# Cross-attention with one PSUM bank for projections, three for turned probabilities, one head more of lead, and sorting transfers issued by GpSimd

## The chip, the cores and the metric

The kernel runs on one NeuronCore of a Trainium2 chip. The metric is device time of one execution in microseconds (us), lower is better. The engines are PE (TensorE: matmuls and transposes), DVE (VectorE), ACT (ScalarE), POOL (GpSimd) and SP (SyncE, which here only issues transfers). "PEq", "SPq" and "ACTq" in rows are those engines' queues.

## What is computed

A decoder of several layers: a Mamba block, a cross-attention, a mixture of experts, a minimal GRU, a delay attention and a soft mixture of experts, each added to x. The change touches the cross-attention alone, which the reference defines so:

```
q = x @ Wq + bq;  k, v = split(context @ Wkv + bkv)      # 16 batches, 16 heads of 16
q = _larope(q, Lq);  k = _larope(k, Lk)                  # rotary turn; Lq = 112, Lk = 375
scores = einsum("bhqd,bhkd->bhqk", q, k) * SCALE
scores = where(context_mask[:, None, None, :], scores, -inf)
out = einsum("bhqk,bhkd->bhqd", softmax(scores), v)
return out.reshape(B, Lq, H * hd) @ Wo + bo
```

## The kernel before

All engines run their own instruction lists and meet at semaphores. `cross_attention` works batch by batch (b = 0 to 15, all unrolled), and within a batch in 16 steps, one for each head. `batch(b, s)` of each engine says what it does in step h; `ahead(b, s, n, step)` calls `step` for head n of batch b, or for head n - 16 of batch b + 1. Heads pass through five stations:

- PE `scores` (L1592): a bf16 matmul of 112x375 into one of three banks `xattn_s_ps`, in step h for head h + 6;
- DVE `bias_scores` (L1703): mask and row minimum, head h + 4;
- ACT `exponentiate` (L1786): head h + 3;
- PE `turn_probs` (L1602): three transposes into one of two banks `xattn_pt_ps`, head h + 2;
- `copy_probs` out of that bank, head h + 1, by ACT (L1792) for nine heads and by DVE (L1709) for seven; every fourth step PE multiplies four heads by the values (`weigh`, L1618) into `xattn_o_ps`.

Between these, each step carries a piece of the projections. In batch b, PE projects the keys of batch b + 2 (`keys`, L1571) and the values of batch b + 1 (`values`, L1582), both into the two banks of `xattn_kv_ps`. DVE turns the keys (`rotate_keys`, L1691), POOL sums them (L1517, L1518), and ACT and POOL take turns to cut them into three bf16 parts (`cast_keys` L1781, n = 0, 1, 2, in the steps of `CAST_AT`; `lessen_keys` L1523). SP stores each part to DRAM as soon as it is cast (`store_parts`, L1444) and, in `load_keys` (L1474), loads them back in another order of rows as `xattn_ks`, four transfers of 1.5 MB together; two of the four need all three parts. `scores` of head 0 of batch b + 2 waits for all four (`ks_loaded`). So the keys of batch b + 2 have the time from step 14 of batch b, where their last part is cast, to step 10 of batch b + 1, where PE in its order reaches the first score that needs them.

SP's list in a batch is: `move_sums(b - 1)` (L1483: four transfers of 56 KB that sort the weighed sums into `value_sum` and `power_sum`, after ACT's `copy_sums` L1797 of step 1), `load_queries(b + 2)` (L1463, after all scores of batch b), `store_parts`, `load_keys`, and in batches 0 to 2 `store_queries` (L1454). DVE inverts the power sums in step 12 (`invert`, L1714), POOL scales (L1542). In batches 0 to 2 POOL also turns query groups (L1533 to L1537) and ACT casts them (L1817, steps 7, 11, 14). ACT issues the load of the next context (L1434) in front of its last copy of values, step 15.

## Time and profile before

| | before |
|---|---|
| runs shown (3) | 2064.53, 2083.47, 3394.13 us; median 2083.47 |
| the profiled execution | 2058.31 us, its span 2056.5 us |
| PE, DVE, ACT, POOL busy, share of the span | 86%, 69%, 51%, 49% |
| cross-attention's 16 batches | from 529 to 822 us of the span |

The times of the profile are microseconds from the start of the span. A row of an engine gives its start, its length, the line of the kernel, the operation, output<-input, and in brackets how long the engine had been idle and what ended the wait.

### The profile page before, as it was taken

Reading aid. Unit: us, or ns where it says so; the run is one execution under the profiler, and the core shown is the slowest. Engines: PE = TensorE matmul, PEld = TensorE weight load, DVE = VectorE, ACT = ScalarE, POOL = GpSimd, SP = SyncE. Lnnn points to the kernel's source line nnn. Section 1 sums busy time; section 2 is a strip of 40 time slices with the busy share of each in tenths; the row PEclk is TensorE's granted clock in tenths of the full one; section 3 lists DMA queues with packets and bytes.
Section 4 is the critical chain, followed back from the end, with each engine's and each line's share of the span. In section 5 each row is a group of like instructions: output and inputs, shape, how many; then the busy total and the mean of one; then the engine's idle time right before and its main releaser. Section 6 shows DMA issues by size and latency. Waiting matters only on the chain. (4 is left out here: it accounts for less than half of the span.)

```text
span 2056.5 us, 33436 instructions
## 1 busy us (share of the span) xinstructions
PE 1775.7 (86%) x11006; PEld 1108.7 (54%) x11006; DVE 1419.7 (69%) x2635; ACT 1047.7 (51%) x1948; POOL 1004.8 (49%) x756
## 2 busy tenths in 40 slices
PE   7957888879889999787888888888689989999799
PEld 4334444445667777444444444444554656665699
DVE  6778999993578888486555655554565348787893
ACT  4776667651788888336554555555323131114342
POOL 1279989881652231036566666665000009764342
PEclk9989999999999999899999998989899999999899
DMA  2034444324687774411546544633940044334640
GB/s 70 4 117 135 135 122 140 121 92 108 147 180 184 182 187 108 124 41 31 174 148 199 187 145 146 201 90 73 295 134 0 1 137 145 113 138 146 224 139 17
DMA packets 147377, 261.12 MB, mean 127 GB/s; under 512 B 39877, under 2 KB 104038, under 8 KB 144534
## 3 DMA queue, kind: packets, MB, share of 16 engines
q1 hardware_dynamic: 129846, 216.22, 35.9%
q0 software_dynamic: 13824, 37.77, 6.1%
q10 hardware_dynamic: 3536, 4.99, 0.9%
q8 instruction: 90, 1.47, 0.3%
q14 instruction: 81, 0.66, 0.1%
HBM read 205.82 MB, written 49.44 MB: 124 GB/s over the span
## 5 line engine op out<-in xcount | busy, mean ns | idle before, releaser
L3128 POOL DMA_INDIRECT moe_y<-ahead,moe_where x144 | 162.0, 1125 | 137.3 <-DVE ahead L3261 106.8
L3191 PE MATMUL moe_up_ps<-moe_w_tile,ahead 128*64 128x352 f32 x1152 | 213.1, 518 | 3.7 <-ACT moe_w_tile L3335 2.6
L2335 POOL TENSOR_TENSOR soft_power<-soft_logit,soft_high 128x1024 f32<-128x1024 f32 x28 | 66.2, 2364 | 290.8 <-DVE soft_high L2409 290.4
L3335 ACT ACTIVATE moe_w_tile<-moe_w 128x1216 f32 x144 | 175.6, 1220 | 23.7 <-issue 19.8
L3122 POOL DMA_INDIRECT ahead<-moe_tok,moe_where x144 | 144.0, 1000 | 56.9 <-issue 42.7
L1786 ACT ACTIVATE xattn_prob<-xattn_sm,xattn_least 112x375 f32<-112x375 f32 x256 | 151.0, 605 | 28.6 <-DVE xattn_least L1703 27.5
L1023 POOL TENSOR_TENSOR mamba_x_state<-mamba_x_state,mamba_cx_all 128x896 f32<-128x896 f32 x64 | 133.8, 2091 | 25.5 <-DVE mamba_x_state L1081 25.5
L1017 POOL TENSOR_TENSOR xn<-mamba_u,mamba_b_all 128x896 f32<-128x896 f32 x64 | 133.7, 2092 | 14.5 <-DMA mamba_b_all<-mamba_b 14.5
L3191 PEld LDWEIGHTS moe_up_ps<-moe_w_tile,ahead 128*64 128x64 f32 x1152 | 84.9, 152 | 102.9 <-issue 91.7
L1703 DVE CUSTOM_DVE_ANT_0 xattn_sm<-xattn_s_ps,wide 112x375 f32<-112x375 f32 x256 | 130.3, 540 | 13.0 <-PE xattn_s_ps L1592 9.7
L1602 PE MATMUL xattn_pt_ps<-ident,xattn_prob 112*125 112x112 f32 x768 | 128.1, 276 | 5.9 <-ACT xattn_pt L1792 3.5
L1602 PEld LDWEIGHTS xattn_pt_ps<-ident,xattn_prob 112*125 112x125 f32 x768 | 115.1, 190 | 32.8 <-issue 13.7
L1081 DVE TENSOR_TENSOR_SCAN mamba_x_state<-xn,mamba_x_in 128x896 f32<-128x896 f32 x64 | 128.7, 2011 | 4.1 <-PE mamba_x_in L1116 4.1
L3255 DVE TENSOR_TENSOR moe_hid<-ahead,moe_up_ps 128x176 f32<-128x176 f32 x144 | 45.8, 333 | 121.3 <-ACT ahead L3341 93.3
L1121 PE MATMUL mamba_y<-mamba_x_state,ident 128*128 128x448 f32 x256 | 108.4, 546 | 19.8 <-POOL mamba_x_state L1023 19.8
L980 ACT ACTIVATE mamba_scaled<-wide,mamba_b_turned 128x256 f32<-128x256 f32 x224 | 96.2, 498 | 46.1 <-PE mamba_x_in L1116 45.2
L3112 DVE COPY moe_w_tile<-moe_w 128x1216 f32 x144 | 109.2, 801 | 11.8 <-issue 11.8
L1121 PE MATMUL mamba_y<-ahead_small,ident 128*128 128x448 f32 x256 | 106.8, 540 | 0.0
L2359 PE MATMUL soft_lg<-soft_phi,xn 128*128 128x512 f32 x224 | 102.4, 600 | 4.4 <-PEq L365 4.4
L2444 ACT ACTIVATE soft_power<-soft_power 128x1024 f32<-128x1024 f32 x28 | 29.7, 1059 | 149.0 <-POOL soft_power L2335 149.0
L2370 PE MATMUL soft_mix<-soft_tok,soft_share 128*128 128x256 f32 x448 | 101.2, 380 | 2.5 <-POOL soft_share L2340 1.3
L1116 PE MATMUL mamba_x_in<-ident,mamba_scaled 128*128 128x128 f32 x448 | 61.5, 277 | 47.7 <-ACT mamba_scaled L980 33.2
(458 smaller groups left out, 4281.8 us busy)
## 6 DMA issues: line engine op xcount, KB each, us to landing
moe_w<-moe_w SPq DMA_DIRECT2D x64, 480.0 KB
soft_w<-soft_w SPq DMA_DIRECT2D x16, 1024.0 KB, 6.5
mamba_b_all<-mamba_b SPq DMA_DIRECT2D x32, 448.0 KB
mamba_cx_all<-mamba_c SPq DMA_DIRECT2D x32, 448.0 KB, 3.9
mamba_cy_all<-mamba_c SPq DMA_DIRECT2D x32, 448.0 KB, 4.9
moe_w_tile<-moe_y SPq DMA_DIRECT2D x14, 1024.0 KB, 7.5
soft_logits<-soft_logit SPq DMA_DIRECT2D x28, 512.0 KB, 2.6
soft_logit<-soft_logits SPq DMA_DIRECT2D x14, 1024.0 KB, 5.2
```

Source lines behind the costliest of these rows:

```text
L1017: pool.tensor_tensor(y_in[:, j % 2], u[:, c0 + j % 2, tok], b_all[:, n % 2], ALU.mult).then_inc(y_fed, 1)
L1023: pool.tensor_tensor(x_state[:, j % 2], x_state[:, j % 2], cx_all[:, n % 2], ALU.mult).then_inc(x_read, 1)
L1081: dve.tensor_tensor_scan(x_state[:, j % 2], x_decay[:, j % 2], x_in[:, 0:HW], 0.0, ALU.mult, ALU.add).then_inc(x_scanned, 1)
L1121: mm = pe.matmul(y[:, j % 2, w, 0:CW], g.ident[:], src[:, j % 2, w * CW:(w + 1) * CW], start=False, stop=False, skip_group_check=True)
L1602: mm = pe.transpose(turned_probs(h)[:, c], prob[:, h % RING, c * KC:(c + 1) * KC], g.ident[0:L, 0:L])
L1703: dve.tensor_tensor_reduce(sm[:, h % RING], s_ps[0:L, (NHEAD * b + h) % S_RING, 0:S2], mask[:, s], -SCALE, BIG, ALU.add, ALU.min, least[:, ...
L1786: act.activation(prob[:, h % RING], sm[:, h % RING], ACT.Exp, bias=least[:, s, h:h + 1], scale=-1.0).then_inc(p_ready, 1)
L3112: copy(w_tile[:, s, i, n:n + 1].rearrange("p a m -> p (a m)"), w[:, ds(e & (RING - 1), 1)].rearrange("p a m -> p (a m)")).then_inc(w_place ...
L3122: pool.indirect_dma_start(xg[:, 2 * s + i], None, tok_dram, bass.IndirectOffsetOnAxis(ap=where[:, 0, t:t + 1], axis=0)).then_inc(gathered[ ...
L3128: pool.indirect_dma_start(y_dram, bass.IndirectOffsetOnAxis(ap=where[:, 1, t:t + 1], axis=0), y_sb[:, 2 * s + i], None).then_inc(y_stored[ ...
L3191: mm = pe.matmul(up_ps[n * HALF:(n + 1) * HALF, i, 0:2 * I], xT[:, s % 2, at:at + HALF], w_tile[:, s, i, n, h * 2 * I:(h + 1) * 2 * I], st ...
L3335: place_weights = weight_placer(act, 0, lambda to, src: act.activation(to, src, ACT.Copy))
```

## The change

- `kv_ps` goes from two banks to one. The two halves of the keys now share it in turn, so PE waits for DVE to have read the first half (`k_half_read`) before it projects the second; the values of chunks 0 and 1 share it side by side, and chunk 2 waits until ACT has copied both.
- `pt_ps` goes from two banks to three (`T_RING`).
- Scores, biasing, exponentials and turned probabilities each run one head further ahead (h + 7, h + 5, h + 4, h + 3). `copy_probs` and `weigh` stay where they were.
- Steps: keys 0, 1, 2, 4 become 1, 2, 5, 6; turning 2, 3, 5, 6 becomes 3, 4, 7, 8; casts 8, 12, 14 become 10, 13, 15; values 8 to 13 become 9, 10, 11, 12, 14, 15. ACT's three copies of values become one of 512 columns in step 13 and one of 256 in step 0 of the next batch. The load of a given context moves from step 15 of one batch to step 5 of the next, six steps later. The inversion is split in halves, steps 11 and 13.
- `move_sums` moves from SP to POOL, at the head of POOL's list of a batch.

```diff
         q_kept, q_turned = k.sem("xattn_q_kept"), k.sem("xattn_q_turned")
+        k_half_read = k.sem("xattn_k_first_half_read")
...
         CK = S2 // KC
-        RING, PT_RING, S_RING = 4, 8, 3
+        RING, PT_RING, S_RING, T_RING = 4, 8, 3, 3
...
             value_sum, power_sum = view(g.region_small, 2 * QUADS * L, [P, 2, DH, L]), view(g.region_small, 2 * (QUADS + DH) * L, [P, 2, DH, L])
-            kv_ps = k.ps(c2, "xattn_kv_ps", [P, 2, 512])
+            kv_ps = k.ps(c2, "xattn_kv_ps", [P, 512])
             s_ps = k.ps(c2, "xattn_s_ps", [P, S_RING, 512])
-            pt_ps = k.ps(c2, "xattn_pt_ps", [P, 2, 512])
+            pt_ps = k.ps(c2, "xattn_pt_ps", [P, T_RING, 512])
...
-            KEYS_AT, ROTATE_AT, CAST_AT = (0, 1, 2, 4), (2, 3, 5, 6), (8, 12, 14)
-            VALUES_AT, COPY_VALUES_AT = (8, 9, 10, 11, 12, 13), (11, 13, 15)
+            KEYS_AT, ROTATE_AT, CAST_AT = (1, 2, 5, 6), (3, 4, 7, 8), (10, 13, 15)
+            VALUES_AT, COPY_TWO_AT, COPY_LAST_AT = (9, 10, 11, 12, 14, 15), 13, 0
+            CONTEXT_AT, INVERT_AT = 5, (11, 13)
...
-            def turned_probs(n):
-                return pt_ps[0:KC, n % 2, 0:CK * L].rearrange("p (c l) -> p c l", l=L)
+            def turned_probs(b, n):
+                return pt_ps[0:KC, (NHEAD * b + n) % T_RING, 0:CK * L].rearrange("p (c l) -> p c l", l=L)
...
             def value_ps(c):
-                return kv_ps[0:KC, c % 2, c // 2 * D:(c // 2 + 1) * D]
+                return kv_ps[0:KC, c % 2 * D:(c % 2 + 1) * D]
...
-                def move_sums(b, s):
-                    sp.wait_ge(o_copied, b + 1)
-                    wait(sp, o_scaled, b - 1)
-                    after_wait(sp, g)
-                    for e, to in enumerate((value_sum, power_sum)):
-                        for n in range(2):
-                            sp.dma_start(to[n * HALF:(n + 1) * HALF, s], o_sb[e::2, s, n::2]).then_inc(o_moved[s], 16)
...
                         sp.wait_ge(q_stored[1], 16 * 2 * BPC)
-                    if b > 0:
-                        move_sums(b - 1, (b - 1) % 2)
...
                         store_queries(OTHERS + 1 + b)
-                for b in range(B - 3, B):
-                    move_sums(b, b % 2)
...
+                def move_sums(b, s):
+                    pool.wait_ge(o_copied, b + 1)
+                    wait(pool, o_scaled, b - 1)
+                    for e, to in enumerate((value_sum, power_sum)):
+                        for n in range(2):
+                            pool.dma_start(to[n * HALF:(n + 1) * HALF, s], o_sb[e::2, s, n::2]).then_inc(o_moved[s], 16)
...
-                    pool.wait_ge(inverted, b + 1)
+                    pool.wait_ge(inverted, DH * (b + 1))
...
                 for b in range(B - 2):
+                    if b > 0:
+                        move_sums(b - 1, (b - 1) % 2)
...
                 for b in range(B - 3, B):
+                    move_sums(b, b % 2)
...
                         wait(pe, k_read, b)
-                    mm = pe.matmul(kv_ps[:, m, 0:S2], w_kv[:, h, m * P:(m + 1) * P], context_of(b)[:, h], start=(h == 0), stop=(h == DH - 1))
+                    if m == 1 and h == 0:
+                        pe.wait_ge(k_half_read, b)
+                    mm = pe.matmul(kv_ps[:, 0:S2], w_kv[:, h, m * P:(m + 1) * P], context_of(b)[:, h], start=(h == 0), stop=(h == DH - 1))
...
-                        pe.wait_ge(v_read, CK * b + 1)
+                        pe.wait_ge(v_read, CK * b + 2)
...
-                    if h >= 2:
-                        pe.wait_ge(*copies(b, h - 2))
+                    if h >= T_RING:
+                        pe.wait_ge(*copies(b, h - T_RING))
                     elif precedes(b):
-                        pe.wait_ge(*copies(b - 1, h - 2 + NHEAD))
+                        pe.wait_ge(*copies(b - 1, h - T_RING + NHEAD))
                     for c in range(CK):
-                        mm = pe.transpose(turned_probs(h)[:, c], prob[:, h % RING, c * KC:(c + 1) * KC], g.ident[0:L, 0:L])
+                        mm = pe.transpose(turned_probs(b, h)[:, c], prob[:, h % RING, c * KC:(c + 1) * KC], g.ident[0:L, 0:L])
...
                     for h in range(NHEAD):
-                        ahead(b, s, h + 6, scores)
-                        ahead(b, s, h + 2, turn_probs)
+                        ahead(b, s, h + 7, scores)
+                        ahead(b, s, h + 3, turn_probs)
...
                 pe.wait_ge(q_kept, 3)
-                for h in range(6):
+                for h in range(7):
                     scores(0, 0, h)
-                for h in range(2):
+                for h in range(3):
...
                     table = (k_cos, k_sin, k_sin, k_cos)[n]
-                    product = dve.scalar_tensor_tensor(turn[:, n], kv_ps[:, m, 0:S2], bk[:, m:m + 1], table, ALU.add, ALU.mult)
+                    product = dve.scalar_tensor_tensor(turn[:, n], kv_ps[:, 0:S2], bk[:, m:m + 1], table, ALU.add, ALU.mult)
+                    if n == 1:
+                        product.then_inc(k_half_read, 1)
...
                     dve.wait_ge(t_ready, NHEAD * b + h + 1)
-                    dve.tensor_copy(pt[:, h % PT_RING], turned_probs(h)).then_inc(pt_ready[0], 1)
-                def invert(b, s):
-                    dve.wait_ge(o_moved[s], 16 * 4 * (b // 2 + 1))
-                    dve.reciprocal(power_sum[:, s], power_sum[:, s]).then_inc(inverted, 1)
+                    dve.tensor_copy(pt[:, h % PT_RING], turned_probs(b, h)).then_inc(pt_ready[0], 1)
+                def invert(b, s, m):
+                    if m == 0:
+                        dve.wait_ge(o_moved[s], 16 * 4 * (b // 2 + 1))
+                    dve.reciprocal(power_sum[:, s, m], power_sum[:, s, m]).then_inc(inverted, 1)
...
                     for h in range(NHEAD):
-                        ahead(b, s, h + 4, bias_scores)
+                        ahead(b, s, h + 5, bias_scores)
...
                             ahead(b, s, h + 1, copy_probs)
-                        if h == 12 and precedes(b):
-                            invert(b - 1, 1 - s)
+                        if h in INVERT_AT and precedes(b):
+                            invert(b - 1, 1 - s, INVERT_AT.index(h))
...
                     dve.scalar_tensor_tensor(bo_centred[:, m:m + 1], bo[:, m:m + 1], bo_mean[:, 0:1], bias_ps[:, 2 + m:3 + m], ALU.subtract, ALU.add)
-                for h in range(4):
+                for h in range(5):
...
                 batches(dve, batch)
-                invert(B - 1, 1)
+                for m in range(DH):
+                    invert(B - 1, 1, m)
...
             def _(act):
-                def copy_values(b, s, c):
-                    if c == 0:
-                        wait(act, pv_done, QUADS * (b - 1))
-                    act.wait_ge(v_ready, CK * b + c + 1)
-                    if c == CK - 1 and follows(b, 3):
-                        load_context(act, b + 3)
-                    act.activation(v[:, s, c, :, 0::2], value_ps(c).rearrange("p (h d) -> p h d", d=HD), ACT.Copy).then_inc(v_read, 1)
+                def copy_two_values(b, s):
+                    wait(act, pv_done, QUADS * (b - 1))
+                    act.wait_ge(v_ready, CK * b + 2)
+                    act.activation(v[:, s, 0:2, :, 0::2], kv_ps[0:KC, 0:2 * D].rearrange("p (c h d) -> p c h d", c=2, d=HD), ACT.Copy).then_inc(v_read, 2)
+                def copy_last_values(b, s):
+                    act.wait_ge(v_ready, CK * (b + 1))
+                    act.activation(v[:, s, 2, :, 0::2], value_ps(2).rearrange("p (h d) -> p h d", d=HD), ACT.Copy).then_inc(v_read, 1)
...
                     act.wait_ge(t_ready, NHEAD * b + h + 1)
-                    act.activation(pt[:, h % PT_RING], turned_probs(h), ACT.Copy).then_inc(pt_ready[1], 1)
+                    act.activation(pt[:, h % PT_RING], turned_probs(b, h), ACT.Copy).then_inc(pt_ready[1], 1)
...
                     for h in range(NHEAD):
-                        ahead(b, s, h + 3, exponentiate)
+                        ahead(b, s, h + 4, exponentiate)
...
                             copy_sums(b - 1, 1 - s)
+                        if h == CONTEXT_AT and follows(b, 3):
+                            act.wait_ge(v_ready, CK * (b + 1))
+                            load_context(act, b + 3)
...
                             cast_keys(b + 2, CAST_AT.index(h))
-                        if follows(b) and h in COPY_VALUES_AT:
-                            copy_values(b + 1, 1 - s, COPY_VALUES_AT.index(h))
+                        if follows(b) and h == COPY_TWO_AT:
+                            copy_two_values(b + 1, 1 - s)
+                        if precedes(b) and h == COPY_LAST_AT:
+                            copy_last_values(b, s)
...
                 act.wait_ge(v_filled, 1)
                 cast_queries(OTHERS, 2)
-                for h in range(3):
+                for h in range(4):
...
```

ACT, one batch after the first three, from the second cast of the keys to what follows the last one. `xattn_prob` is the exponential of a head, `xattn_pt` a copy of turned probabilities, `xattn_part` a cast of the keys, `xattn_v` a copy of values, `ahead_small<-xattn_o_ps` the copy of the sums. Before:

```order
L1781 ACTIVATE xattn_part<-xattn_key 128x750
L1786 ACTIVATE xattn_prob<-xattn_sm,xattn_least 112x375
L1772 ACTIVATE xattn_v<-xattn_kv_ps 125x256
L1786 ACTIVATE xattn_prob<-xattn_sm,xattn_least 112x375
L1792 ACTIVATE xattn_pt<-xattn_pt_ps 125x336
L1781 ACTIVATE xattn_part<-xattn_key 128x750
L1786 ACTIVATE xattn_prob<-xattn_sm,xattn_least 112x375
L1434 DMA ahead<-ctxT 128x2x375
L1772 ACTIVATE xattn_v<-xattn_kv_ps 125x256
```

After, the same stretch:

```order
L1788 ACTIVATE xattn_part<-xattn_key 128x750
L1775 ACTIVATE xattn_v<-xattn_kv_ps 125x512
L1793 ACTIVATE xattn_prob<-xattn_sm,xattn_least 112x375
L1799 ACTIVATE xattn_pt<-xattn_pt_ps 125x336
L1793 ACTIVATE xattn_prob<-xattn_sm,xattn_least 112x375
L1788 ACTIVATE xattn_part<-xattn_key 128x750
L1793 ACTIVATE xattn_prob<-xattn_sm,xattn_least 112x375
L1799 ACTIVATE xattn_pt<-xattn_pt_ps 125x336
L1779 ACTIVATE xattn_v<-xattn_kv_ps 125x256
L1793 ACTIVATE xattn_prob<-xattn_sm,xattn_least 112x375
L1804 ACTIVATE ahead_small<-xattn_o_ps 128x448
L1793 ACTIVATE xattn_prob<-xattn_sm,xattn_least 112x375
```

Between the last two casts there is now a 512-column copy of values in place of one of 256; the last cast stands behind the exponential of head 19 (head 3 of the next batch) in place of head 17, and the context load no longer follows it but stands in step 5 of the next batch.

SP, from the stores of the key parts of one batch to the query loads for the next. `ahead_small<-ahead_small` are the four sorting transfers. Before:

```order
L1444 DMA xattn_k_parts<-xattn_part 128x2x375 x3
L1474 DMA xattn_ks<-xattn_k_parts 16x6000
L1474 DMA xattn_ks<-xattn_k_parts 32x6000
L1474 DMA xattn_ks<-xattn_k_parts 48x6000
L1474 DMA xattn_ks<-xattn_k_parts 32x6000
L1483 DMA ahead_small<-ahead_small 64x2x112 x4
L1463 DMA xattn_qs<-xattn_q_parts 48x1792 x2
L1463 DMA xattn_qs<-xattn_q_parts 32x1792
```

After:

```order
L1446 DMA xattn_k_parts<-xattn_part 128x2x375 x3
L1476 DMA xattn_ks<-xattn_k_parts 16x6000
L1476 DMA xattn_ks<-xattn_k_parts 32x6000
L1476 DMA xattn_ks<-xattn_k_parts 48x6000
L1476 DMA xattn_ks<-xattn_k_parts 32x6000
L1465 DMA xattn_qs<-xattn_q_parts 48x1792 x2
L1465 DMA xattn_qs<-xattn_q_parts 32x1792
```

The sorting transfers are gone from between the key loads and the query loads.

POOL, from the last scaling ahead of batch 2's turning of queries on (batch 1 has the same order). `wide<-wide,ahead` x4 is the turning of a query group. Before:

```order
L1542 TENSOR_TENSOR wide<-ahead_small 128x2x112
L1533 TENSOR_TENSOR wide<-wide,ahead 128x448 x4
L1536 TENSOR_TENSOR wide<-wide 128x448
L1537 TENSOR_TENSOR wide<-wide 128x448
L1517 TENSOR_TENSOR xattn_key<-xattn_turn 128x375
L1518 TENSOR_TENSOR xattn_key<-xattn_turn 128x375
L1527 TENSOR_TENSOR wide<-wide,xattn_q_part 128x896
L1523 TENSOR_TENSOR xattn_key<-xattn_key,xattn_part 128x750
```

After:

```order
L1539 TENSOR_TENSOR wide<-ahead_small 128x2x112
L1534 DMA ahead_small<-ahead_small 64x2x112 x4
L1522 TENSOR_TENSOR wide<-wide,ahead 128x448 x4
L1525 TENSOR_TENSOR wide<-wide 128x448
L1526 TENSOR_TENSOR wide<-wide 128x448
L1506 TENSOR_TENSOR xattn_key<-xattn_turn 128x375
L1507 TENSOR_TENSOR xattn_key<-xattn_turn 128x375
L1516 TENSOR_TENSOR wide<-wide,xattn_q_part 128x896
```

The four transfers stand ahead of the turning of the queries and of the sum of the keys.

## Rows read from the trace of the kernel before

**Rows 1.** Windows: us, busy time by engine (instructions), granted PE clock, DMA share, GB/s

```profile
529.00:820.00 291.00, 269.24 (x2792) 207.40 (x2792) 228.86 (x704) 245.74 (x510) 106.40 (x94) 0.98 0.73 170
```

**Rows 2.** Timeline, PE: start us, us, row; first scores of batches 5, 9, 10, 15

```profile
628.26 0.32 PE L1592 MATMUL xattn_s_ps<-xattn_ks,xattn_qs 128*112 128x375 bf16 x1
...
699.81 0.37 PE L1592 MATMUL xattn_s_ps<-xattn_ks,xattn_qs 128*112 128x375 bf16 x1 [1.21 <-DMA xattn_ks<-xattn_k_parts]
...
716.80 0.32 PE L1592 MATMUL xattn_s_ps<-xattn_ks,xattn_qs 128*112 128x375 bf16 x1
...
805.45 0.37 PE L1592 MATMUL xattn_s_ps<-xattn_ks,xattn_qs 128*112 128x375 bf16 x1 [1.57 <-DMA xattn_ks<-xattn_k_parts]
```

**Rows 3.** Timeline, ACT: last cast of the keys of batch 10, context load

```profile
704.96 0.82 ACT L1781 ACTIVATE xattn_part<-xattn_key 128x750 bf16<-128x750 f32 x1
705.02 0.37 ACTq L1434 DMA_DIRECT2D ahead<-ctxT  x1
```

**Rows 4.** Windows: one key pass in its two parts, and the sum of six such parts

```profile
699.80:705.80 6.00, 5.99 (x60) 4.92 (x64) 4.98 (x14) 4.75 (x11) 2.32 (x3) 1.00 0.41 105
705.80:716.80 11.00, 10.79 (x125) 8.40 (x123) 9.41 (x31) 9.24 (x20) 1.73 (x3) 1.00 0.91 214
...
sum 53.40, PE 50.93 PEld 39.66 DVE 44.28 ACT 45.90 POOL 16.23; mean PE 8.49 PEld 6.61 DVE 7.38 ACT 7.65 POOL 2.71
```

**Rows 5.** Waits from 535 to 815 us: total, times, longest

```profile
DVE xattn_pt L1709 <- PE xattn_pt_ps L1602: 37.2, 48, 2.7
...
DVE ahead_small L1714 <- DMA ahead_small<-ahead_small: 4.6, 3, 2.6
```

**Rows 6.** Timeline: steps of PE with values, the weighing, two exponentials

```profile
701.34 0.78 PE L1618 MATMUL xattn_o_ps<-xattn_pt,xattn_v 125*32 125x112 f32 x24
...
702.59 0.32 PE L1592 MATMUL xattn_s_ps<-xattn_ks,xattn_qs 128*112 128x375 bf16 x1
...
703.51 0.32 PE L1592 MATMUL xattn_s_ps<-xattn_ks,xattn_qs 128*112 128x375 bf16 x1
...
716.56 1.10 ACT L1786 ACTIVATE xattn_prob<-xattn_sm,xattn_least 112x375 f32<-112x375 f32 x2
```

**Rows 7.** Groups by line, 535 to 815 us: busy us, mean ns, idle before

```profile
L1792 ACT ACTIVATE xattn_pt<-xattn_pt_ps 125x336 f32<-125x336 f32 x137 | 60.2, 440 | 13.4 <-PE xattn_pt_ps L1602 13.4
...
L1781 ACT ACTIVATE xattn_part<-xattn_key 128x750 bf16<-128x750 f32 x42 | 34.6, 825 | 3.0 <-POOL xattn_key L1518 3.0
...
L1772 ACT ACTIVATE xattn_v<-xattn_kv_ps 125x256 f32<-125x256 f32 x45 | 17.7, 393 | 0.0
```

**Rows 8.** DMA issues, 640 to 800 us: KB each, median us to landing

```profile
xattn_ks<-xattn_k_parts SPq DMA_DIRECT2D x19, 375.0 KB, 5.9
...
ahead_small<-ahead_small SPq DMA_DIRECT2D x38, 56.0 KB, 5.5
ahead<-ctxT ACTq DMA_DIRECT2D x5, 375.0 KB, 3.9
```

**Rows 9.** Timeline, SP: sorting transfers and the query loads behind them

```profile
710.80 2.58 SPq L1483 DMA_DIRECT2D ahead_small<-ahead_small  x4
716.29 1.98 SPq L1463 DMA_DIRECT2D xattn_qs<-xattn_q_parts  x3
```

**Rows 10.** The page's costliest groups: the only transfers that POOL issues

```profile
L3122 POOL DMA_INDIRECT ahead<-moe_tok,moe_where x144 | 144.0, 1000 | 56.9 <-issue 42.7
```

**Rows 11.** Timeline, batch 1: POOL turns queries, ACT copies sums and casts queries

```profile
552.41 4.43 POOL L1533 TENSOR_TENSOR wide<-wide,ahead 128x448 f32<-128x448 f32 x4
...
556.38 0.55 ACT L1797 ACTIVATE ahead_small<-xattn_o_ps 128x448 f32<-128x448 f32 x1
...
562.75 0.94 ACT L1817 ACTIVATE xattn_q_part<-wide 128x896 bf16<-128x896 f32 x1
```

**Rows 12.** Windows: a stretch in which PE stalls, and the next

```profile
570.80:574.20 3.40, 1.72 (x13) 1.13 (x16) 3.40 (x13) 2.60 (x6) 3.40 (x4) 0.97 0.68 142
574.20:577.60 3.40, 3.40 (x31) 2.50 (x32) 0.99 (x5) 3.00 (x7) 3.32 (x4) 0.53 1.02 259
```

5 lines of the change are left out of this document (2 added, 3 removed).

## The prediction

> **What bounds the kernel now.** I read the windows over the cross-attention first. Its 291 us hold 269.24 us of busy PE [rows 1], so all engine idleness that the change could win back is at most some 22 us, 1% of the kernel. Only a loss can be larger than that.
>
> Next I looked at where PE starts the first score of each batch. Four such starts stand in [rows 2], batches 5, 9, 10 and 15. From 628.26 to 805.45 are ten batches, 17.7 us each. I call one of them a key pass. Two of the rows end a wait of 1.21 and 1.57 us for `xattn_ks`, the four key loads.
>
> The timeline says how such a pass is built. Batch 9 starts at 699.81 [rows 2]. The last cast of the keys of batch 10 ends at 704.96 + 0.82 = 705.78 [rows 3], 5.97 us later. Batch 10 starts at 716.80, 11.02 us after that. The reader should see a ring: first score, then four heads later the last cast, then store, load and the next first score. Its first part is engine work, its second part is transfers. The windows of the two parts [rows 4] show it: DMA share 0.41 in the first, 0.91 at 214 GB/s in the second. The transfer part is close to full. PE has little idleness in both (5.99 of 6.00, 10.79 of 11.00 us), so engines and ring are nearly balanced, and a longer ring shows at once.
>
> Last the waits [rows 5]: DVE waits 37.2 us for turned probabilities. That is what the change goes at, but it is not what starts a batch.
>
> **The lead.** With scores of head h + 7, the first score that needs the new keys stands in PE's step 9, where it was step 10. The last cast moves from ACT's step 14 to 15. The cast is therefore behind the exponential of head 19 where it was behind head 17, and the keys are wanted one step sooner: twelve steps between them become ten. Walk from the first score, time 0. PE does steps 9 to 12, four steps with a score, three transposes and a value matmul, 0.92 us each (702.59 to 703.51), and one weighing of 0.78 us [rows 6], so the second chunk of values is ready at about 4 x 0.92 + 0.78 = 4.5 us. Only then can ACT make its copy of 512 columns in step 13, since both chunks are in one copy. 256 columns take 0.393 us and 336 take 0.440 [rows 7], so I take 0.6. Behind it ACT does exponential 18 (0.55, half of 1.10 [rows 6]), a copy (0.44), exponential 19 (0.55) and the cast (0.825) [rows 7]: 4.5 + 0.1 for the signal + 0.6 + 0.55 + 0.44 + 0.55 + 0.83 = 7.6 us. Before it is 5.97, so **+1.6 us a pass**. The bounds are +0.5, if the values never hold ACT back, and +3.0, if PE runs part of it at half clock.
>
> **The third bank** gives the copies one step more between transposes and copy. The 37.2 us of DVE will shrink. I count nothing for it, because DVE then waits for the next score instead. The work that hides it is the transfer part of the ring, and if that cover were gone it would be worth what PE's idleness is, 53.40 - 50.93 = 2.5 us in three passes [rows 4], 0.8 us a pass.
>
> **One bank for projections** adds waits to PE's list: the second half of the keys in step 5 waits for DVE's step 4, values chunk 2 in step 14 for ACT's copy in step 13, the next keys in step 1 for ACT's step 0. Behind them in PE's list stand scores and transposes. In my walk each of them is released within 0.1 to 0.2 us of when PE comes to it, and PE has by then more slack than that before the next key wait. Zero, bounds 0 and +0.5 a pass (in the +3.0 above).
>
> **The sorting transfers.** On SP they take 2.58 us of issue, from 710.80 to 713.38, and SP's next transfer starts at 716.29 [rows 9], as it waits for scores. So SP gains nothing in a late pass. Before, they are issued behind the key loads and move behind them. Now POOL issues them as soon as the sums are copied, in step 1, that is some 3 us after the last cast and in the middle of the nearly full transfer part. They are 4 x 56 KB [rows 8], 0.229 MB, which at 214 GB/s [rows 4] is 1.07 us. I take **+0.8 us a pass**, bounds 0 (they slip between) and 1.1. The context load is issued today at 705.02, just ahead of the last cast's end [rows 3]. It moves to six steps later, still in the transfer part. The same bytes in the same part: zero. Its bounds are -0.8 (the store gets through sooner) and +1.8 (375 KB at 214 GB/s [rows 8], now wholly among the loads where today it may fill a gap ahead of them).
>
> What POOL pays to issue one, no row shows for this kind. SP pays 2.58/4 = 0.65 us [rows 9], POOL's indirect transfers 1.0 us each [rows 10]. I take 1.0, being POOL's own, 4.0 us for four. In late passes POOL idles over that. In batches 1 and 2 it does not: POOL starts to turn queries at 552.41, now it must wait for the copy of the sums (556.38 + 0.55) and issue, so it starts at 560.9, 8.5 us later. It finishes some 6.7 us after its start (4.43 us and two more operations of half that together), near 567.6, and ACT's cast in step 7, which ran at 562.75 [rows 11], stalls some 5 us with all exponentials behind it. A part of that replaces the key wait: **+4 us each in batches 1 and 2**, bounds +1.5 and +7.
>
> The Trainium skill, page DMA: Bandwidth & Descriptors, section Anatomy of one DMA, gives a fixed cost near 2.0 us for one transfer issued by GpSimd. If POOL were held for all of it, the two batches would cost 8 us together more; the sum here goes by the rows.
>
> What SP's relief does win is early: DVE waited three times, 4.6 us in all, for the sorted sums [rows 5], which stood behind the query stores on SP. **-4.6 us**, bounds 0 and -6.
>
> **The ends.** The last batch has one more step after its first score, and the last sums are sorted by POOL with nothing to hide it: +1 us, bounds 0 and +3. **The clock.** From 570.80 PE is busy 1.72 of 3.40 us, and the next 3.40 us are granted 0.53, near the level of 1.2 GHz [rows 12]. A pass longer by 2.4 us means a PE stall of about 3 us ahead of each first score, so such drops will come more often, right where the walk above is PE's. +3 us for all, bounds 0 and +14.
>
> **The sum.** Ten passes of +2.4 are +24. The four passes before them: two of +2.4, two of +4, less 4.6, are +8.2. Ends +1, clock +3: +36. The profiled execution is 2058.3 us, so 2094. That execution is 6 us under the lowest and 25 us under the median of the runs shown, 2083.47; I stay with the profile's own time and leave the rest to the range.
>
> **Rivals.**
> - The losses add up: the clock drops in most passes and the context load delays the keys by half its bound. A pass then costs +3.0 + 1.1 + 0.9 = +5.0, and ten passes, 8 for the early ones and the end make some +60: 2118. For it speak the near full transfer part and [rows 12]; against it that PE's stall may fall short of what lowers the clock. It decides against the forecast from about +2.8 us a pass.
> - Hidden: SP's relief and the smoother copies cancel the longer ring, because ACT gets ahead while PE stalls. The walk then shows 6.5 us instead of 7.6 and the sums slip between: +0.5 x 10 + 4 = +9, 2067. By the Trainium skill, same page, section Issuing engines are not separate DMA queues, another issuing engine saves only the time to issue, as the transfers share the same DMA engines. By that rule the move to POOL can give no transfer time.
> - Faster: the first score to last cast takes under 5.5 us and the transfers stay at 11 us, since nothing of ACT's list is late in truth. Then PE's idleness goes, 0.8 x 10, and the 4.6 us: -13, 2045. For it speaks DVE's 37.2 us; against it that all that work lies outside the ring. It decides from a ring below 17 us. It would still not be 2%.
>
> **How the numbers follow.** About 2%, 41 us, is what a measurement of this kernel can tell from no change. Forecast (+15 to +41): 0.47. Losses add up (+41 to +80): 0.30. Hidden (-5 to +15): 0.15. Faster: 0.08, of which 0.02 beyond 2%. So faster 0.02, same 0.68, slower 0.30. The range leaves out the faster case and the end of the losses: 2063 to 2128.
>
> **What would show it.** In the profile after: first scores 19 to 21 us apart; 7 to 8 us from first score to last cast; the key wait of PE several times larger in total; DVE's wait for transposes smaller; sorting transfers on POOL inside the transfer part; ACT's cast of queries near 568 in batch 1. The prediction is wrong if passes stay below 18.5 us, or if the last cast comes within 6.5 us.

## The result, and the profile after

Median of ten runs each: 2119.94 us after (2113.17 to 2125.76) and 2061.79 us before, ratio 1.0272 with a 95% interval of 1.0241 to 1.0303. (The ratios here and below are not the quotients of the two medians, from which they differ by up to 0.002.) The change makes the kernel slower, by more than 2%. The profiled execution takes 2121.39 us, its span is 2119.6 us; that of before had 2056.5, so 63.1 us are to be found. (One run of before took 3394.13 us; it is left out of the ratio.)

First the ten key passes, from the first score of batch 5 to that of batch 15, as windows with the columns of [rows 1]. Before:

```profile
628.30:805.40 177.10, 167.90 (x1793) 130.39 (x1791) 145.59 (x448) 153.97 (x325) 52.30 (x48) 1.00 0.74 177
```

After:

```profile
646.50:861.00 214.50, 184.53 (x1793) 146.41 (x1793) 151.67 (x456) 153.15 (x309) 75.36 (x88) 0.90 0.64 146
```

PE has the same 1793 matmuls, but is busy 16.6 us longer, with a granted clock of 0.90 where it was 1.00, and idle for 30.0 us where it was idle for 9.2. Both add up to the 37.4 us that ten passes are longer. The traffic falls from 177 to 146 GB/s: the bytes are the same, only spread over more time.

The first scores, which answer to [rows 2] (timeline, PE):

```profile
646.51 0.56 PE L1595 MATMUL xattn_s_ps<-xattn_ks,xattn_qs 128*112 128x375 bf16 x1 [4.08 <-DMA xattn_ks<-xattn_k_parts]
...
732.09 0.56 PE L1595 MATMUL xattn_s_ps<-xattn_ks,xattn_qs 128*112 128x375 bf16 x1 [3.58 <-DMA xattn_ks<-xattn_k_parts]
...
753.57 0.37 PE L1595 MATMUL xattn_s_ps<-xattn_ks,xattn_qs 128*112 128x375 bf16 x1 [1.92 <-DMA xattn_ks<-xattn_k_parts]
...
860.95 0.56 PE L1595 MATMUL xattn_s_ps<-xattn_ks,xattn_qs 128*112 128x375 bf16 x1 [3.89 <-DMA xattn_ks<-xattn_k_parts]
```

A pass takes (860.95 - 646.51) / 10 = 21.4 us, where it took 17.7. The score itself tells the second half of the story: 0.32 us long with no wait before [rows 2], 0.56 us behind the stalls of 3.58 to 4.08 us shown, where the clock is low already. Behind the stall of 1.92 us the clock falls a little later. Of the ten passes one escapes up to its last cast, that of batch 6, with the shortest stall (timeline, PE: its first score, and the third one behind that of 753.57):

```profile
667.59 0.37 PE L1595 MATMUL xattn_s_ps<-xattn_ks,xattn_qs 128*112 128x375 bf16 x1 [1.41 <-DMA xattn_ks<-xattn_k_parts]
...
756.22 0.52 PE L1595 MATMUL xattn_s_ps<-xattn_ks,xattn_qs 128*112 128x375 bf16 x1
```

The pass that the prediction walked through, batch 9 to 10, in parts; the second and third row together answer to the first of [rows 4], the last to its second:

```profile
730.00:732.10 2.10, 0.01 (x1) 0.01 (x1) 0.30 (x1) 1.33 (x2) 1.16 (x2) 0.68 1.10 282
732.10:737.60 5.50, 5.50 (x36) 4.69 (x40) 3.42 (x10) 2.27 (x4) 1.24 (x2) 0.50 0.25 61
737.60:742.30 4.70, 4.65 (x58) 3.61 (x50) 3.61 (x11) 2.71 (x6) 1.42 (x2) 1.00 0.15 44
742.30:753.60 11.30, 9.38 (x103) 7.19 (x95) 8.47 (x27) 9.47 (x21) 4.12 (x6) 1.00 0.91 189
```

PE stalls for the keys, and the first 5.5 us of work behind the stall are granted 0.50, 1.2 GHz. It does its steps 9 and 10, from 732.09 on, at 1.8 us each, and one step at 0.92 us when the clock is back (timeline, PE):

```profile
733.93 0.52 PE L1595 MATMUL xattn_s_ps<-xattn_ks,xattn_qs 128*112 128x375 bf16 x1
...
735.73 0.52 PE L1595 MATMUL xattn_s_ps<-xattn_ks,xattn_qs 128*112 128x375 bf16 x1
...
738.39 0.32 PE L1595 MATMUL xattn_s_ps<-xattn_ks,xattn_qs 128*112 128x375 bf16 x1
...
739.31 0.32 PE L1595 MATMUL xattn_s_ps<-xattn_ks,xattn_qs 128*112 128x375 bf16 x1
```

ACT waits for the values of those steps, and the order of the walk follows (timeline, ACT; answers to [rows 3]):

```profile
739.59 0.64 ACT L1775 ACTIVATE xattn_v<-xattn_kv_ps 125x512 f32<-125x512 f32 x1 [2.77 <-PE xattn_kv_ps L1585]
740.11 0.60 ACT L1793 ACTIVATE xattn_prob<-xattn_sm,xattn_least 112x375 f32<-112x375 f32 x1
740.60 0.44 ACT L1799 ACTIVATE xattn_pt<-xattn_pt_ps 125x336 f32<-125x336 f32 x1
740.93 0.61 ACT L1793 ACTIVATE xattn_prob<-xattn_sm,xattn_least 112x375 f32<-112x375 f32 x1
741.44 0.83 ACT L1788 ACTIVATE xattn_part<-xattn_key 128x750 bf16<-128x750 f32 x1
```

The last cast ends at 742.27, 10.2 us after the first score, where it was 5.97.

The waits from 529 to 865 us (answer to [rows 5]; total, times, longest):

```profile
DVE xattn_sm L1708 <- PE xattn_s_ps L1595: 58.7, 29, 9.7
...
PE xattn_s_ps L1595 <- DMA xattn_ks<-xattn_k_parts: 34.6, 12, 4.4
ACT xattn_v L1775 <- PE xattn_kv_ps L1585: 26.4, 14, 2.9
...
DVE xattn_turn L1694 <- PE xattn_kv_ps L1574: 22.5, 28, 1.1
...
ACT xattn_q_part L1824 <- POOL wide L1526: 9.3, 2, 4.8
...
DVE xattn_pt L1714 <- PE xattn_pt_ps L1605: 3.4, 6, 0.8
```

What the third bank was to take away is gone: 37.2 us have become 3.4, and DVE's wait for sorted sums is no longer listed. In their place DVE waits for the next scores and PE for keys.

**Where the 63.1 us lie**, from first scores as above: ten passes +37; batches 1 to 2, 2 to 3, 3 to 4 and 4 to 5 +7.1, +2.6, +1.8 and -0.3; batch 0 to 1 -0.3; the last sixteen scores +4.0; ahead of the first score +7.3, of which 4.3 in the prologue; behind the last score +3.6.

The other runs say which of the outer parts belong to the change. The prologue, from PE's first query projection to the first score, takes 25.2 to 25.5 us in the kernel before and the five made from it, and 29.5 to 29.8 us in the changed kernel and the seven made from it. The 3.0 us ahead of it don't belong to the change: the first query projection starts at 503.76 in the profile of before and at 504.7 to 507.3 in the five made from it, and the code up to there is the same. From the last score to the output projection it is 12.3 us before and 17.8 us after. In between, POOL's last scaling is over and PE still waits (timelines, POOL and PE; before, then after):

```profile
830.42 0.66 POOL L1542 TENSOR_TENSOR wide<-ahead_small 128x224 f32<-128x224 f32 x1 [6.97 <-DVE ahead_small L1714]
831.43 1.08 PE L1195 MATMUL xattn_proj_out_acc<-wide,ahead 128*128 128x448 f32 x1 [7.28 <-PEq L1324]
```

```profile
890.22 0.65 POOL L1539 TENSOR_TENSOR wide<-ahead_small 128x224 f32<-128x224 f32 x1 [2.96 <-DVE ahead_small L1720]
896.48 1.83 PE L1195 MATMUL xattn_proj_out_acc<-wide,ahead 128*128 128x448 f32 x2 [12.58 <-PEq L1325]
```

From the end of that scaling to the projection it is 0.35 us before and 5.6 us after.

### The profile page after: what moved, and what is told of

Same layout as the page of the kernel before. It is cut to its first block and busy times, and to the rows that moved or that the text cites. A ratio compares the mean times of both kernels' runs of the same rounds, so it can differ in the third digit from the quotient of the medians.

```text
span 2119.6 us, 33432 instructions
## 1 busy us (share of the span) xinstructions
PE 1804.2 (85%) x11006; PEld 1135.2 (54%) x11006; DVE 1423.3 (67%) x2651; ACT 1048.4 (49%) x1932; POOL 1044.6 (49%) x820
## 5 line engine op out<-in xcount | busy, mean ns | idle before, releaser
L1708 DVE CUSTOM_DVE_ANT_0 xattn_sm<-xattn_s_ps,wide 112x375 f32<-112x375 f32 x256 | 135.9, 543 | 89.4 <-PE xattn_s_ps L1595 60.7
L1605 PEld LDWEIGHTS xattn_pt_ps<-ident,xattn_prob 112*125 112x125 f32 x768 | 129.1, 208 | 41.7 <-issue 25.8
L1605 PE MATMUL xattn_pt_ps<-ident,xattn_prob 112*125 112x112 f32 x768 | 136.3, 291 | 14.0 <-ACT xattn_pt L1799 12.9
L1595 PE MATMUL xattn_s_ps<-xattn_ks,xattn_qs 128*112 128x375 bf16 x256 | 91.0, 357 | 40.5 <-DMA xattn_ks<-xattn_k_parts 34.6
L3124 DVE COPY moe_w_tile<-moe_w 128x1216 f32 x144 | 109.0, 799 | 15.3 <-issue 14.4
L2652 PE MATMUL soft_yp<-soft_shareT,soft_xt 128*128 128x128 f32 x896 | 103.4, 277 | 0.0
```

What stands on the lines that cost most here:

```text
L1605: mm = pe.transpose(turned_probs(b, h)[:, c], prob[:, h % RING, c * KC:(c + 1) * KC], g.ident[0:L, 0:L])
L1708: dve.tensor_tensor_reduce(sm[:, h % RING], s_ps[0:L, (NHEAD * b + h) % S_RING, 0:S2], mask[:, s], -SCALE, BIG, ALU.add, ALU.min, least[:, ...
L2652: mm = pe.matmul(acc[:, s % 2, m * P:(m + 1) * P], y[:, c, m * P:(m + 1) * P], shareT[:, s % 2, c * P:(c + 1) * P], start=(c == 0), stop=( ...
```

## The experiments

Two lengths are read in every trace, as means over ten passes: **A**, first score of a batch to the end of the last cast, and **D**, from there to the next first score. A + D is the pass. "Half clock" is the time within the ten passes in which the granted clock was below 1.00.

| kernel | median us | ratio to before (95%) | pass, us | A, us | D, us | half clock, us |
|---|---|---|---|---|---|---|
| before (profile) | 2061.79 | 1 | 17.7 | 6.1 | 11.6 | 0 |
| changed | 2119.94 | 1.0272 (1.0241 to 1.0303) | 21.4 | 9.3 | 12.1 | 44 |
| a_sums_sp | 2090.31 | 1.0195 (1.0153 to 1.0237) | 19.9 | 8.5 | 11.4 | 18 |
| a_scores6 | 2087.08 | 1.0199 (1.0169 to 1.0229) | 19.4 | 7.5 | 11.9 | 14 |
| a_context0 | 2141.95 | 1.0448 (1.0398 to 1.0498) | 23.9 | 9.7 | 14.2 | 72 |
| a_context10 | 2113.74 | 1.0302 (1.0269 to 1.0334) | 21.7 | 9.5 | 12.3 | 43 |
| a_cast13 | 2100.21 | 1.0226 (1.0187 to 1.0266) | 20.6 | 7.6 | 13.0 | 38 |
| a_warm | 2141.43 | 1.0440 (1.0407 to 1.0472) | 21.9 | 7.5 | 14.4 | 0 |
| a_warm8 | 2099.35 | 1.0266 (1.0234 to 1.0299) | 19.9 | 7.9 | 12.0 | 7 |
| b_sums_pool | 2077.20 | 1.0133 (1.0101 to 1.0166) | 19.6 | 6.7 | 13.0 | 20 |
| b_sums_act | 2103.29 | 1.0268 (1.0235 to 1.0302) | 22.1 | 6.1 | 16.0 | 41 |
| b_cast15 | 2051.31 | 1.0008 (0.9987 to 1.0029) | 18.1 | 6.7 | 11.4 | 3 |
| b_context10 | 2052.42 | 1.0006 (0.9987 to 1.0026) | 17.9 | 6.2 | 11.8 | 3 |
| b_swap_cast13 | 2054.64 | 1.0036 (1.0019 to 1.0054) | 17.7 | 4.8 | 12.9 | 0 |

Names with a_ start from the changed kernel, with b_ from the one before. The first four experiments (a_sums_sp, b_sums_pool, a_context0, b_cast15) ran beside a before of 2053.5 us, the next four (a_warm, a_cast13, a_context10, b_context10) beside 2050.8, the last four beside 2047.4: compare ratios. The ranges in microseconds that the texts below expected were set against 2058 to 2062.

### The sorting transfers, put back to SP and moved alone

a_sums_sp is the changed kernel with `move_sums` in SP's list again:

```diff
-                    pool.wait_ge(o_copied, b + 1)
+                    sp.wait_ge(o_copied, b + 1)
...
-                            pool.dma_start(to[n * HALF:(n + 1) * HALF, s], o_sb[e::2, s, n::2]).then_inc(o_moved[s], 16)
+                            sp.dma_start(to[n * HALF:(n + 1) * HALF, s], o_sb[e::2, s, n::2]).then_inc(o_moved[s], 16)
```

> The changed kernel with the sorting transfers issued by SP again, as before; all else as changed. Two theories of the 58 us. Ring: a pass is the time from a batch's first score to the last cast of the next keys (9.2 to 10.3 us in the changed kernel, 6.0 before) plus the transfers (12.1 us on average, 11.7 before). Then SP's issue gives back only what the sorting transfers add to the transfer part, some 0.5 us a pass or 5 us, and some 5 us in batch 1 (25.0 us long where it was 17.9), and loses the early waits for the sums again: 2105 to 2116. Rival, transfers: the GpSimd issue and its traffic are the main loss: 2075 to 2090.

b_sums_pool makes the opposite edit in the kernel before.

> The kernel before with the sorting transfers issued by GpSimd; all else as before. Ring: first score to last cast stays at 6.0 to 6.3 us, the transfer part grows by 0.3 to 0.8 us a pass, batch 1 grows by about 5 us from the late turning of queries, less 4.6 us of early waits: 2064 to 2074. Rival, transfers: 2085 or more. Third possibility, that freeing SP is a gain: under 2058.

Undoing the move takes 1.6 us off a pass; making it alone adds 1.9, of which 1.4 in D. Both are more than the 0.5 and the 0.3 to 0.8 us expected of the ring. The ratio of a_sums_sp, 1.0195, lies between what the two theories had; that of b_sums_pool, 1.0133, is where the rival's range begins. DMA issues of b_sums_pool over its ten passes (answer to [rows 8]; KB each, median us to landing):

```profile
xattn_ks<-xattn_k_parts SPq DMA_DIRECT2D x20, 375.0 KB, 6.8
```

A key load takes 6.8 us to land where it took 5.9, and the keys land 12.9 us after the last cast, where it was 11.5 (means of ten). That is dearer than the 1.07 us that the bytes need at 214 GB/s. It isn't the bytes alone: in the eight passes in which a context load goes out just ahead of the key loads the keys land 1.7 us later than before, in the last two, which have none, 0.6 and 0.1 us later. The longer D makes PE stall, and half clock appears in a kernel that had none in these passes, so A grows too.

The move also accounts for PE's wait behind POOL's last scaling. From that scaling to the output projection it is 5.6 us in b_sums_pool, as in all eight kernels in which POOL issues the transfers, and 0.35 us in a_sums_sp, as in the other five. What takes the 5.3 us the profile does not show.

On POOL the issue is cheap. All its 64 rows in the changed kernel (one line's instructions: min/median/max ns):

```profile
L1534 POOL DMA_DIRECT2D ahead_small<-ahead_small x64: 614/614/852, 568.3 to 886.6; - x64
```

b_sums_act hands the same four transfers to ACT, right behind `copy_sums`, in the kernel before:

```diff
-                            sp.dma_start(to[n * HALF:(n + 1) * HALF, s], o_sb[e::2, s, n::2]).then_inc(o_moved[s], 16)
+                            act.dma_start(to[n * HALF:(n + 1) * HALF, s], o_sb[e::2, s, n::2]).then_inc(o_moved[s], 16)
```

> The kernel before with the four sorting transfers issued by ACT right behind its copy of the sums, so at the time at which GpSimd issued them when they were moved there (that made the transfer part 13.0 us where it is 11.6, and the kernel 1.3% slower). Theory (it is the place in time that costs, among the key loads and on a queue of its own, whoever issues): transfer part 12.5 to 13.3 us, ratio to before 1.008 to 1.018; ACT also spends some 2.5 us of issue in each batch, outside first score to last cast. Rival (it is GpSimd's kind of transfer): transfer part 11.4 to 11.9 us, ratio 0.998 to 1.004.

Neither theory had what came. It costs 4.4 us a pass, all in D, but for another reason. The keys land 11.8 us after the last cast, nearly as before; PE comes to the score 4.2 us after that. ACT's own list shows why (timeline):

```profile
761.95 0.54 ACT L1792 ACTIVATE ahead_small<-xattn_o_ps 128x448 f32<-128x448 f32 x1
762.52 3.82 ACTq L1787 DMA_DIRECT2D ahead_small<-ahead_small  x4
766.44 0.61 ACT L1773 ACTIVATE xattn_prob<-xattn_sm,xattn_least 112x375 f32<-112x375 f32 x1 [3.95 <-DVE xattn_least L1690]
```

Four issues hold ACT for 3.8 us, and all exponentials wait behind them. Most of them are no dearer there: the median is 0.63 us, but single ones take up to 2.2 us (one line's instructions: min/median/max ns), as single ones of SP do in the kernel before, up to 2.0 us around a median of 0.61:

```profile
L1787 ACTq DMA_DIRECT2D ahead_small<-ahead_small x64: 601/632/2216, 559.5 to 890.4; - x64
```

The keys land 0.4 us later than before where ACT issues the four and 1.4 where GpSimd does. That does not show that GpSimd's queue counts, since the moment differs too. From GpSimd all four go out 2.8 to 4.7 us after the last cast; from ACT two do so at 2.6 and 3.2, and the other two at 4.2 to 6.5. And with everything held up, the next query loads of b_sums_act go out behind the landing of the keys, 15.2 us after the last cast in the pass shown; in b_sums_pool they go out 10.5 us after it, with the keys still in flight (timelines, SP; b_sums_act, then b_sums_pool):

```profile
775.15 1.23 SPq L1463 DMA_DIRECT2D xattn_qs<-xattn_q_parts  x3
```

```profile
754.04 1.23 SPq L1463 DMA_DIRECT2D xattn_qs<-xattn_q_parts  x3
```

Whether the queue or the moment makes the difference of about 1 us stays open.

### One head of lead taken back

```diff
-                        ahead(b, s, h + 7, scores)
+                        ahead(b, s, h + 6, scores)
```

The scores ahead of batch 0 are six again, too.

> The changed kernel with scores at h + 6 in place of h + 7 and all other leads as changed, so that PE wants the new keys in step 10 again, one step later. Ring: first score to last cast is one PE step shorter, 8.0 to 8.4 us in place of 9.3, passes 20.2 to 20.6, ratio to before 1.018 to 1.024. Rival (biasing then waits for each score as it comes, and that costs more than the step saves): 1.027 to 1.040.

2.1 us less a pass, nearly all in A, which is 6.8 us in five of ten passes, at most 0.3 above it in another, and 8.2 to 8.5 where the clock dropped. That is more than the ring had (8.0 to 8.4 for A), as fewer drops came with it.

This and a_sums_sp are the two single edits that give back most: in the ratio 0.0073 and 0.0077 of 0.0272. They weren't tried together, so about 0.012 has no experiment of its own.

### PE kept busy ahead of the first score

Does the clock account for the rest of A? a_warm puts 24 small matmuls, whose result nobody uses, ahead of step 9; a_warm8 puts 8.

```diff
+                def warm():
+                    for n in range(24):
+                        pe.matmul(o_ps[:, 452:512], g.mean_w[:], g.mean_w[:, 0:60], start=True, stop=True)
...
+                        if h == 9:
+                            warm()
```

> The changed kernel with 24 small fp32 matmuls of 60 columns more in each batch, put into PE's list in front of step 9, where PE waits for the keys; their result goes to unused columns and nothing is left out. In the changed kernel PE idles 3.58 us ahead of batch 9's first score, the granted clock is 0.50 for the 5.5 us behind it, and four PE steps take 1.80 us where they take 0.92 at full clock. Theory (the half clock behind each stall is what makes first score to last cast 9.3 us and not the 7.6 of the walk): fewer or no clock drops, 7.6 to 8.0 us, passes 1.2 to 1.7 us shorter, 2095 to 2108 in spite of the added work. Rival (the clock is a sign and not a cause, the ring waits for something else): 2118 to 2140.

> As a_warm, with 8 small matmuls in each batch in place of 24. With 24 (5.5 us of PE a batch) no clock drop was left and first score to last cast was 7.5 us in every pass, but PE was full and so set the pass, 21.9 us. With 8 (1.8 us) PE has room. Theory (the clock costs 1.7 us a pass in first score to last cast): few drops, 7.6 to 8.2 us, transfer part 12 to 12.6, passes 19.7 to 20.5, ratio to before 1.015 to 1.022 where the changed kernel has 1.027. Rival (no gain, the filler is paid in full): 1.027 or more.

In a_warm there is no drop at all, and A is 7.5 us in all ten passes, as the theory had it. Its time, 2095 to 2108, is a miss: PE has no time left to give (windows):

```profile
640.00:800.00 160.00, 159.65 (x1662) 135.43 (x1660) 109.27 (x332) 112.12 (x226) 57.54 (x66) 1.00 0.67 152
```

In a_warm8 nine passes have A between 7.5 and 7.6, and one, the only one with a drop, has 10.4. That one and the next, from first score to last cast:

```profile
727.80:738.30 10.50, 10.43 (x86) 8.43 (x86) 7.01 (x20) 4.97 (x10) 2.68 (x3) 0.71 0.20 54
749.50:757.10 7.60, 7.55 (x86) 6.17 (x86) 6.61 (x20) 6.07 (x12) 3.74 (x3) 1.00 0.53 143
```

The same 86 matmuls take 10.4 us at 0.71 and 7.6 at 1.00. A is thus 7.6 us by the order of the lists, as walked, and what it has above that is the clock. A, D and the pass came as expected of a_warm8, the ratio did not. In the profiled execution the pass is 1.6 us shorter than the changed kernel's; the ratio over four runs is 1.0266, and its interval covers the changed kernel's 1.0272, so as a whole no gain is shown. The profiled execution is the shortest of the four, 3.7 us below their median; where the rest of the 16 us went isn't settled.

A stall isn't always followed by a drop. In a_sums_sp PE waits 3.24 us for the keys of batch 9, longer than in some passes of the changed kernel that lost their clock; the score is at full speed, the 7.9 us behind it are granted 1.00, and A is 7.9 us (timeline, PE):

```profile
725.16 0.37 PE L1597 MATMUL xattn_s_ps<-xattn_ks,xattn_qs 128*112 128x375 bf16 x1 [3.24 <-DMA xattn_ks<-xattn_k_parts]
```

So the length of the one stall alone doesn't decide; what else does, these runs don't tell.

### The last cast, in both kernels

a_cast13 casts earlier in the changed kernel; b_cast15 casts one step later in the one before.

```diff
-            KEYS_AT, ROTATE_AT, CAST_AT = (1, 2, 5, 6), (3, 4, 7, 8), (10, 13, 15)
+            KEYS_AT, ROTATE_AT, CAST_AT = (1, 2, 5, 6), (3, 4, 7, 8), (10, 12, 13)
```

> The changed kernel with the casts of the keys in ACT's steps 10, 12, 13 in place of 10, 13, 15, so that the last cast stands ahead of the 512-column copy of values and of two exponentials. Ring: first score to last cast falls from 9.3 us to 5.6 to 6.5, passes to 18 to 19 us, the stalls get short enough that clock drops are few: 2078 to 2092. Rival (one bank and its waits in PE's list set the pass): 2112 or more, since those waits stay and the value copy comes later.

```diff
-            KEYS_AT, ROTATE_AT, CAST_AT = (0, 1, 2, 4), (2, 3, 5, 6), (8, 12, 14)
+            KEYS_AT, ROTATE_AT, CAST_AT = (0, 1, 2, 4), (2, 3, 5, 6), (8, 12, 15)
```

> The kernel before with one number changed: the last cast of the keys in ACT's step 15 in place of 14. Ring: the last cast comes one step later, behind one more exponential and the wait for its score, so first score to last cast 7.0 to 7.6 us in place of 6.0 to 6.3, every pass 1.0 to 1.4 us longer, the kernel 12 to 20 us: 2073 to 2082. Rival (the engines and the one bank, not the ring, set the pass): a cast that is one step later costs nothing, 2058 to 2064.

In a_cast13 the keys land 10.8 us after the last cast and 2.2 us before PE asks for them: the waits from 640 to 850 us hold none for `xattn_ks`. What PE waits for instead is the single bank:

```profile
PEld xattn_kv_ps L1585 <- ACT xattn_v L1775: 20.6, 10, 2.1
ACT xattn_v L1779 <- PE xattn_kv_ps L1585: 20.2, 10, 2.5
PE xattn_kv_ps L1585 <- ACT xattn_v L1775: 18.8, 10, 1.9
```

1.9 us in every pass: chunk 2 of the values waits for ACT's copy of the first two, ACT then for chunk 2. The changed kernel has no such wait: there ACT's copy ends at 740.23 and PE starts chunk 2 at 740.29. The edit itself makes it, since the cast now stands ahead of the copy and waits for POOL (timeline, ACT):

```profile
715.07 0.83 ACT L1788 ACTIVATE xattn_part<-xattn_key 128x750 bf16<-128x750 f32 x1 [1.12 <-POOL xattn_key L1512]
715.80 0.60 ACT L1775 ACTIVATE xattn_v<-xattn_kv_ps 125x512 f32<-125x512 f32 x1
```

A is 7.6 us, and not the 5.6 to 6.5 expected, with this wait in it. So a_cast13 takes the wait for keys away and puts another in its place; its gain of 0.0046 doesn't tell what the keys are worth in the changed kernel.

b_cast15 is a miss for what was expected of the ring: A grows by 0.6 and not by 1.0 to 1.4, D shrinks by 0.2, and the whole is unchanged within 0.3%. Its profiled pass is 0.4 us longer, 4 us in ten passes, which that interval doesn't exclude. So the run refutes the size of the step, and not that it is passed on. PE is busy 166.33 of 178.00 us in it.

b_swap_cast13 casts the last part in step 13 of the kernel before, and puts the query stores of the early batches behind the next sorting transfers on SP.

```diff
-            KEYS_AT, ROTATE_AT, CAST_AT = (0, 1, 2, 4), (2, 3, 5, 6), (8, 12, 14)
+            KEYS_AT, ROTATE_AT, CAST_AT = (0, 1, 2, 4), (2, 3, 5, 6), (8, 11, 13)
...
+                    if 0 < b < NCH:
+                        store_queries(OTHERS + b)
...
-                    if b < NCH - 1:
-                        store_queries(OTHERS + 1 + b)
```

> The kernel before with two edits that the ring asks for: the casts of the keys in steps 8, 11, 13 in place of 8, 12, 14, and SP's query stores of batches 0 to 2 behind the next sorting transfers in place of ahead of them. Ring: the last cast 0.5 to 1.0 us sooner, passes from 17.7 to at best PE's own 16.8 to 17.2 us, and the 4.6 us of early waits for the sums mostly gone: ratio 0.994 to 0.997. Rival (PE's own work sets the pass already): 0.998 to 1.001.

It was meant to beat both kernels and is 0.4% slower than before. A falls by 1.3 us and D grows by 1.3 (DMA issues from 628 to 806 us):

```profile
xattn_ks<-xattn_k_parts SPq DMA_DIRECT2D x20, 375.0 KB, 7.7
```

The loads start earlier and take longer, 7.7 us for 5.9. The edit brings one thing more with it: ACT's context load stayed in step 15, so with the last cast in step 13 it goes out among the key loads, 0.7 us behind the end of that cast in most passes (timeline, ACT):

```profile
706.07 0.83 ACT L1781 ACTIVATE xattn_part<-xattn_key 128x750 bf16<-128x750 f32 x1
...
707.55 0.42 ACTq L1434 DMA_DIRECT2D ahead<-ctxT  x1
```

In the last two of the ten passes, which have no such load, the keys land 11.3 and 10.8 us after the last cast, in the others 11.5 to 14.6. But PE waits for keys only once in the ten passes, 1.6 us. With PE at 16.8 busy us a pass, the pass stays at 17.7.

### The context load

```diff
-            CONTEXT_AT, INVERT_AT = 5, (11, 13)
+            CONTEXT_AT, INVERT_AT = 0, (11, 13)
```

> The changed kernel with the context load issued in ACT's step 0, close behind the last cast, where it stood before the change, in place of step 5. If the context load among the key loads costs up to 1.8 us a pass, the transfer part shrinks from 12.1 to about 11 and the time to 2100 to 2108. Ring theory with the context load hidden anyway: 2116 to 2124, no change within 0.3%.

```diff
-            CONTEXT_AT, INVERT_AT = 5, (11, 13)
+            CONTEXT_AT, INVERT_AT = 10, (11, 13)
```

> The changed kernel with the context load in ACT's step 10, behind the first score that waits for the keys, in place of step 5. Step 0 in place of step 5 made the transfer part 14.2 us where it is 12.1. Theory (the DMA engines share their time between the queues, so every byte issued while the key loads run delays them): the transfer part falls to 10.8 to 11.6 us and the time to 2103 to 2113. Rival (step 0 was bad only since it held up the store of the last part; at step 5 nothing is lost any more): 2117 to 2123.

b_context10 issues it in step 10 of the kernel before:

```diff
-                    if c == CK - 1 and follows(b, 3):
-
-                        load_context(act, b + 3)
...
+                        if h == 10 and follows(b, 3):
+                            act.wait_ge(v_ready, CK * (b + 1))
+                            load_context(act, b + 3)
```

> The kernel before with the context load moved from step 15, just ahead of the last cast's end, to step 10 of the next batch (behind the first score). Same theory: the transfer part falls from 11.6 us to 10.5 to 11, passes to 17 us, where PE's own work (16.8 us) takes over: 2048 to 2056 beside 2058 to 2062 for before, that is a ratio of 0.995 to 0.998. Rival (the load ahead of the store is hidden): ratio 0.999 to 1.001. If the context comes too late for the keys' projection it is over 1.002.

Out of the transfer part altogether (step 10), the load gains nothing in either kernel: the interval of a_context10 overlaps the changed kernel's, that of b_context10 holds 1. So its place in step 5 costs nothing. Earlier, in step 0, where a gain was expected, it costs 1.7% (1.0448 / 1.0272). It is then issued with the key loads (timeline, queues):

```profile
757.19 0.36 SPq L1446 DMA_DIRECT2D xattn_k_parts<-xattn_part  x1
757.74 3.07 SPq L1476 DMA_DIRECT2D xattn_ks<-xattn_k_parts  x4
```

```profile
757.96 0.38 ACTq L1436 DMA_DIRECT2D ahead<-ctxT  x1
```

and a key load takes long to land (DMA issues, 640 to 850 us):

```profile
xattn_ks<-xattn_k_parts SPq DMA_DIRECT2D x16, 375.0 KB, 9.1
```

9.1 us for 6.1 in the changed kernel. D grows by 2.1 us, and with it the stall and the half clock, 72 us of the ten passes. Before, the same load went out 0.8 us ahead of the last cast's end [rows 3], landed in 3.9 us [rows 8], and moving it away won nothing: there it had a start on the key loads. Step 0 is not where it stood before, as the text on a_context0 has it, but 0.9 us behind the last cast.

## Why the prediction was right or wrong

The time, 2119.94 us, lies in the range, and the sign is right. The class is not: the forecast had "within 2%" at 0.68, and the case that came is the rival "the losses add up", given 0.30 and 2118 us. That this number fits so well is luck: the rival had +5.0 us a pass with a delay by the context load, and some 10 us for all the rest; measured are +3.7 a pass, no such delay, and 26 us for the rest.

The sum said +36 us, the profile shows +63.1. Of the 27 us between them 10 lie in the ten passes (37, where the sum had 24 and 3 for the clock), 3 in the early passes, and 14 around and at the end of the stage, where the sum had 1.

- **What bounds the kernel.** The key pass does set the time: 37 of 63 us lie in ten of them, with PE's wait for keys at 34.6 us. As a ring that passes on every change it was drawn too rigid: in b_swap_cast13 A fell by 1.3 us and D took it all back, beside a floor of 16.8 us of PE work a pass. How much of that is the floor and how much the context load among the key loads is open.
- **The lead, +1.6 us a pass.** The walk to 7.6 us holds at full clock to a tenth (a_warm 7.5, a_warm8 7.5 to 7.6 in nine passes). Measured A is 9.3, +3.2 us. The bound of +3.0 "if PE runs part of it at half clock" was the right description of what was normal, and was itself passed in passes such as the one shown (10.2).
- **The clock, +3 us for all: the term that failed in the passes.** The prediction saw that a stall of 3 us stands ahead of each first score and that [rows 12] show half clock behind one, and then charged it as an exception. It came in nine of ten passes, 44 us at half clock (the tenth, with no drop, has A of 7.6), and costs 9.3 - 7.6 = 1.7 us a pass, 17 us in ten, beyond the bound of +14. The two feed each other: where PE stalls the clock mostly falls, and at the lower clock A, and with it the pass, gets longer. That a stall needn't do it, the 3.24 us in a_sums_sp show.
- **The sorting transfers, +0.8 a pass.** Mis-sized where they are taken alone: +1.4 us of landing in b_sums_pool, above the bound of 1.1. In the changed kernel D grows by 0.5 and shrinks by 0.7 when they go back to SP, and A by 0.9 with it, for less half clock. The working by bytes at the best rate was too cheap. What the move costs once, 5.3 us between POOL's last scaling and the output projection, was not in the sum.
- **The context load, zero.** Right, shown in both kernels. The bound of +1.8 is near what step 0 costs (+2.1).
- **The third bank, zero.** DVE's 37.2 us fell to 3.4, and it now waits for scores, as the prediction had it. No run changes the bank alone.
- **One bank, zero.** It holds in the late passes of the changed kernel: from 640 to 850 us PE's waits show only the keys. It has no room to spare, as a_cast13 shows, where a later copy costs 1.9 us a pass. It missed the prologue, where no scores lie between the halves (timeline, PE):

```profile
516.86 1.62 PE L1574 MATMUL xattn_kv_ps<-ahead 128*128 128x375 f32 x2 [1.29 <-DVE xattn_turn L1694]
```

The 4.3 us of the prologue were not priced. That this wait and the lower clock there (0.66 from 503.8 to 529.0 us, 0.83 before) are all of it was not tried.

- **POOL's issue, 1.0 us each.** Measured 0.61; indirect transfers were the wrong neighbour, SP's 0.65 [rows 9] the right one. The stall of ACT in batch 1 came in the size of the walk, 4.79 us for "some 5"; both POOL's start and ACT's cast came some 3 us later in the batch than walked, so the difference held (timelines, POOL and ACT; answers to [rows 11]):

```profile
568.26 2.73 POOL L1534 DMA_DIRECT2D ahead_small<-ahead_small  x4 [6.98 <-ACT ahead_small L1804]
571.01 4.41 POOL L1522 TENSOR_TENSOR wide<-wide,ahead 128x448 f32<-128x448 f32 x4
```

```profile
577.86 0.95 ACT L1824 ACTIVATE xattn_q_part<-wide 128x896 bf16<-128x896 f32 x1 [4.79 <-POOL wide L1526]
```

The Trainium skill, page DMA: Bandwidth & Descriptors, section Anatomy of one DMA, has a fixed cost near 2.0 us for a transfer issued by GpSimd. These rows show that the engine isn't held for it, only for 0.61 us.

- **SP's relief, -4.6.** DVE's wait for sums is gone from the changed kernel, and is 16.8 us where SP issues them again. The early passes gained nothing from it: they are +10.9 us for +8.2 in the sum.
- **The ends, +1: the other term that failed.** +4.0 in the last scores, 4.3 in the prologue, and 5.5 from the last score to the output projection, of which 5.3 go with the transfers on POOL. From the projection on the kernel after is 1.9 us shorter; no run ties that, or the 3.0 us ahead of the prologue, to the change.

The Trainium skill, same page, section Issuing engines are not separate DMA queues, has it that a move to another engine can save only the time to issue. That was borne out for gains: none of the three kernels that have the transfers on another engine than SP is faster than its base with SP. But the move is not neutral either. The transfers go out earlier on the new engine, and the keys land 1.4 us later with GpSimd; on ACT, 3.8 us of a busy engine come on top.

## What to carry to other kernels

Where PE waits for a transfer once in every pass and is otherwise full, price a longer wait twice: once as the wait, and once as the half clock on the work behind it, by the rows of the same shape at either clock, and for every pass, not as an exception, when the profile already shows one such drop behind a stall. Before giving a pipeline more lead, follow what the lead pushes back in the list of each engine: one head more of scores asked for the new keys one step sooner, and undoing that alone won back a quarter of the loss. Leave small transfers behind the big ones that an engine waits for, as SP's list had them here, and give them to an engine that can spare the issue. When an experiment moves one step of a list, look what it now stands ahead of: in a_cast13 that made a new wait, in b_swap_cast13 it put the context load among the key loads.

## What the runs showed of the hardware that was not expected

- Four transfers of 56 KB, moved from behind the key loads on SP's queue to GpSimd's and so among them, made the keys land 1.4 us later; at 214 GB/s their bytes are worth 1.07. Nearly all of it came in passes with a context load in flight too (1.7 us against 0.1 and 0.6).
- In all eight kernels in which POOL issued these transfers, PE started the output projection 5.6 us after POOL's last scaling, and 0.35 us after it in the six in which SP or ACT issued them.
- Issuing one of them takes 0.61 us on SP and POOL and 0.63 on ACT by the median. But single issues take up to 2.0 us on SP and 2.2 on ACT, so four held ACT for 3.8 us; on POOL none took over 0.85.
- A load of 375 KB is free just ahead of the last cast's end or from step 5 on, and costs 2.1 us a pass when issued with the key loads.
- A stall of 1.92 us of PE was still followed by 1.2 GHz (753.57, then 0.52 us for a score), one of 1.41 us was not (667.59, and A of 7.6 us in that pass). In a_sums_sp one of 3.24 us was not either.
